# Attention outputs formed with channels on the partitions, from probabilities divided beforehand, in the FFN phases of a Macaron block

## The chip, the cores and the metric

The kernel runs on one core of one Trainium2 chip. The time is device microseconds of one execution; of the kernel before it is the median of three runs, 2437.93 us (2436.02 to 2438.91). The profile is of one further execution.

## The reference, cut to what matters

The input x is (4, 1024, 128). A transformer with local attention ("FFN", two layers) stands before and after a 16-head attention with binary weights; each enters the residual stream with factor 0.5. The change touches the local attention of the FFN, which runs in both FFN phases:

```python
def local_attention(q, k, v):            # 8 heads of 64 channels, windows of 64 tokens
    ...                                  # each window looks at itself and the one before
    sim = jnp.einsum('bhwid,bhwjd->bhwij', bq, bk)
    sim = jnp.where(mask, -jnp.finfo(sim.dtype).max, sim)
    attn = jax.nn.softmax(sim, axis=-1)
    out = jnp.einsum('bhwij,bhwjd->bhwid', attn, bv)
    return out.reshape(b, h, n, d)

def _layer(x, wqkv, ...):
    h = shift_token(x)
    qkv = h @ wqkv                       # then l2norm, scales, rotary_xpos on q and k
    o = local_attention(q, k, v)
    x = x + o @ wo
    h = shift_token(x)                   # then layer norm
    a, g = jnp.split(h @ w1 + b1, 2, axis=-1)
    x = x + (a * jax.nn.gelu(g)) @ w2 + b2
```

Everything in the FFN is float32.

## The kernel before

The program is a row of phases: setup, FFN (f0), projections, 16-head attention, output, layer norm, FFN (f1), store. `ffn_phase` (from L372) is called twice. It works on tiles of 128 tokens; a tile holds these tokens of all four batches, b = 0 to 3. There are 2 layers x 8 tiles, 16 tiles per phase.

The loop is a software pipeline over three tiles: a turn (L593 on TensorE, L742 on ScalarE, L897 on VectorE, L971 on GpSimd) does the end of tile f (output projection, layer norm, gated FFN), the attention of tile n, and the start of tile x (q, k and v). A phase has one turn with x alone, one with n and x, 14 with all three (8 in the loop of layer 0, 6 in that of layer 1), one with n and f, one with f alone. Each engine carries out its turn in the order written there, and waits on semaphores. A turn has four parts, parted by blank lines in the code; the text calls them quarters. TensorE begins each with a projection of q and k (L492): of batch 3 of tile n in the first, of batches 0, 1, 2 of tile x in the others.

One batch of a tile goes this way. TensorE projects q and k into banks 0 and 1 (L492) and v into bank 6 (L499). ScalarE squares (L676), VectorE multiplies by the rotary tables (L829, L834) and sums the squares (L840), GpSimd adds the two parts of the rotation (L956), clips the sums (L962) and, after the logarithm and the exponential of ScalarE (L690, L693), normalises (L968). TensorE turns q and k (L507), ScalarE evicts them (L701), TensorE forms mask and scores (L515, L522), VectorE finds the row maximum and adds its negative (L845, L849), ScalarE exponentiates (L706), in place in `rot`. TensorE turns the probabilities (L532), ScalarE evicts them to `probsT` (L711).

Then come the outputs (L543): the turned probabilities are the stationary operand and v the moving one, with a 65th column of ones in v, so that tokens come out on the partitions and the sum of the probabilities beside them. VectorE takes the reciprocal of that sum (L857) and multiplies (L860, into `o`), TensorE turns `o` with four turns (L552, `turn_outputs`), ScalarE evicts it to `oT` (L717), and the next tile's turn projects it out (L559).

Two windows of 64 tokens make 128 rows of a tile; each of the 16 matmuls of a batch (8 heads x 2 windows) has 64 stationary columns and writes to one half of the partitions, the windows in turn.

Turned q and k, scores, turned probabilities, outputs and turned outputs of one batch all use the same two banks, `pair(b)`: banks 2 and 3 for even b, 4 and 5 for odd b. So the turn of q and k of a batch waits (`ot_evicted`, L505) until the outputs of the batch two before it are evicted. The residual sum is on VectorE (L869, a copy of one column, and L872), the token shift on ScalarE (L724, L725), and TensorE's centring matmul (L565) waits for it. ScalarE loads the table for the gelu before the first gelu of a turn (L739), and that for exponential and logarithm after the third (L787).

Of the kernel before, what the change touches and what calls it, by code (L numbers as in the profile page):

```python
# [371 lines left out]
def ffn_phase(nc, m, name):  # L372
    ctx = ExitStack()
    with ctx:
# [3 lines left out]
        def sem(n):  # L378
# [15 lines left out]
        v_cur = [sb(f"v_cur{b}", [P, FH, FD + 1]) for b in range(B)]  # L394
        v_mix = [sb(f"v_mix{b}", [P, FH, FD + 1]) for b in range(B)]
        rden = sb("rden", [P, B, FH])
        o = [sb(f"o{i}", [P, INNER]) for i in range(2)]
# [13 lines left out]
                 "max_ready", "shift_ready", "p_ready", "pt_ready", "pt_evicted", "pv_ready", "rd_ready",  # L411
                 "o_ready", "ot_ready", "ot_evicted")
        (qk_ready, v_ready, sq_ready, ss_ready, ssc_ready, rn_log, rn_ready,
         rot_done, add_done, k_ready, tr_ready, qk_evicted, v_evicted, s_ready,
         max_ready, shift_ready, p_ready, pt_ready, pt_evicted, pv_ready, rd_ready,
         o_ready, ot_ready, ot_evicted) = [sem(s) for s in per_b]
# [64 lines left out]
        def _(pe):  # L481
            for s in (qk_ready, v_ready, tr_ready, s_ready, pt_ready, pv_ready, ot_ready):
                pe.sem_inc(s, B)
# [45 lines left out]
            def turn_probs(n, b):  # L529
                pe.wait_ge(p_ready, n.cur(b))  # L530
# [5 lines left out]
            def outputs(n, b):  # L536
# [3 lines left out]
                pe.wait_ge(vprev_done[b], n.copied())  # L540
                for h in range(FH):
                    for w in range(2):
                        last = nc.tensor.matmul(  # L543
                            pair(b)[WIN * w:WIN * (w + 1), h // 4, (h % 4) * (FD + 1):(h % 4 + 1) * (FD + 1)],
                            probsT[b % 2][:, h, WIN * w:WIN * (w + 1)], (v_cur if w else v_mix)[b][:, h, :],
                            start=True, stop=True)
                last.then_inc(pv_ready, 1)

            def turn_outputs(n, b):
                pe.wait_ge(o_ready, n.cur(b))  # L550
                for i in range(4):
                    last = nc.tensor.transpose(pair(b)[:, 0, i * P:(i + 1) * P], o[b % 2][:, i * P:(i + 1) * P], m.ident[:, :])  # L552
                last.then_inc(ot_ready, 1)
# [39 lines left out]
            def turn(n, f, x):  # L593
                if n:
                    project_qk(n, 3)
                    turn_qk(n, 1)
                    turn_probs(n, 0)
                if f:
                    project_out(f)
                if n:  # L600
                    scores(n, 1)
                    outputs(n, 0)
                    project_v(n, 3)
                    turn_outputs(n, 0)
                if f:
                    centre(f)

                if x:
                    project_qk(x, 0)
                if n:  # L610
                    turn_qk(n, 2)
                    turn_probs(n, 1)
                if f:
                    variance(f, n)
                if n:
                    scores(n, 2)
                    outputs(n, 1)
# [4 lines left out]
                if n:  # L622
                    turn_outputs(n, 1)
# [7 lines left out]
                if n:  # L631
                    turn_qk(n, 3)
                    turn_probs(n, 2)
# [1093 lines left out]
```

## Time and profile before

| | us |
|---|---|
| median of 3 runs | 2437.93 |
| the profiled execution | 2444.11 |
| its span | 2441.1 |
| TensorE busy (matmuls) | 2267.7 |
| VectorE busy | 1802.2 |
| ScalarE busy | 1502.4 |
| GpSimd busy | 769.5 |

A row of the timeline shows when a group of instructions starts and how long it lasts to its modelled end; where TensorE works back to back, the distance between two starts is the price of the first. A float32 matmul shows as two records. A row of the windows gives the busy time of TensorE's matmuls, its weight loads (PEld), VectorE (DVE), ScalarE (ACT) and GpSimd (POOL), in this order. "Idle before" is the engine's idle time ahead of the row and what ended it.

### The profile page before, as it was taken

Reading aid. Unit: us, or ns where it says so; the run is one execution under the profiler, and the core shown is the slowest. Engines: PE = TensorE matmul, PEld = TensorE weight load, DVE = VectorE, ACT = ScalarE, POOL = GpSimd, SP = SyncE. Lnnn points to the kernel's source line nnn. Section 1 sums busy time; section 2 is a strip of 40 time slices with the busy share of each in tenths; the row PEclk is TensorE's granted clock in tenths of the full one; section 3 lists DMA queues with packets and bytes.
Section 4 is the critical chain, followed back from the end, with each engine's and each line's share of the span. In section 5 each row is a group of like instructions: output and inputs, shape, how many; then the busy total and the mean of one; then the engine's idle time right before and its main releaser. Section 6 shows DMA issues by size and latency. Waiting matters only on the chain. (4 is left out here: it accounts for less than half of the span.)

```text
span 2441.1 us, 49236 instructions
## 1 busy us (share of the span) xinstructions
PE 2267.7 (93%) x17324; PEld 1078.4 (44%) x17324; DVE 1802.2 (74%) x2550; ACT 1502.4 (62%) x1989; POOL 769.5 (32%) x692
## 2 busy tenths in 40 slices
PE   3899999999998879999999999997999999999996
PEld 2455555555555312222222222223555555555553
DVE  3677677677775489989989899925767777777773
ACT  2466666666665416767767677775666666666663
POOL 2534333343442350212112113004434434433430
PEclk9999999999999869999999999998999999999998
DMA  5221111111110160211211111002111111111111
GB/s 128 50 45 41 40 40 41 42 40 41 41 42 19 47 147 5 54 30 36 51 30 39 48 30 44 14 1 47 38 45 42 39 43 41 41 40 41 41 31 35
DMA packets 156681, 104.53 MB, mean 43 GB/s; under 512 B 105255, under 2 KB 132177, under 8 KB 154257
## 3 DMA queue, kind: packets, MB, share of 16 engines
q1 hardware_dynamic: 122000, 72.32, 12.6%
q0 software_dynamic: 32656, 29.30, 5.3%
q10 hardware_dynamic: 1904, 1.31, 0.2%
q8 instruction: 74, 1.21, 0.2%
q14 instruction: 47, 0.38, 0.1%
HBM read 34.68 MB, written 8.65 MB: 18 GB/s over the span
## 5 line engine op out<-in xcount | busy, mean ns | idle before, releaser
L1474 DVE TENSOR_REDUCE att_neg_half<-psum 128x1 f32<-128x512 f32 x1024 | 655.2, 685 | 32.2 <-PE psum L1375 30.1
L1449 ACT ACTIVATE att_probs<-psum 128x1024 f32<-128x1024 f32 x512 | 496.0, 1021 | 246.0 <-PE psum L1398 244.3
L956 POOL TENSOR_TENSOR f_rot<-f_rot 128x1024 f32<-128x1024 f32 x128 | 302.2, 2361 | 556.3 <-DVE f_rot L834 556.3
L829 DVE TENSOR_TENSOR f_rot<-psum,tab 128x1024 f32<-128x1024 f32 x128 | 156.8, 1225 | 270.9 <-ACT f_sq L676 201.1
L968 POOL TENSOR_TENSOR f_rot<-f_rot,f_rnorm 128x1024 f32<-128x1024 f32 x128 | 243.6, 1903 | 283.8 <-ACT f_rnorm L693 283.8
L1398 PE MATMUL psum<-Q,K 96*128 96x512 bf16 x1024 | 272.8, 389 | 11.3 <-issue 10.7
L492 PE MATMUL psum<-wqkv,f_hT 128*128 128x512 f32 (+1 forms) x512 | 252.1, 616 | 33.0 <-DMA f_hT<-xs 16.5
L1409 PE MATMUL psum<-att_probs,att_vq 128*9 128x512 f32 x2048 | 271.9, 603 | 0.6 <-ACT att_probs L1449 0.6
L1375 PE MATMUL psum<-Km,Qm 32*128 32x512 bf16 x704 | 167.4, 409 | 15.0 <-DVE psum L1506 13.1
L706 ACT ACTIVATE f_rot<-f_rot 128x1024 f32<-128x1024 f32 x128 | 135.3, 1057 | 70.5 <-DVE f_rot L849 69.8
L834 DVE TENSOR_TENSOR f_rot<-psum,tab 128x512 f32<-128x512 f32 x256 | 163.7, 681 | 0.0
L882 DVE SCALAR_TENSOR_TENSOR f_u<-psum,b_all,f_u 114x512 f32<-114x512 f32 x96 | 71.8, 748 | 122.0 <-ACT f_u L739 122.0
L849 DVE TENSOR_TENSOR f_rot<-psum,f_neg_max 128x1024 f32<-128x1024 f32 x128 | 156.8, 1225 | 4.3
L845 DVE TENSOR_REDUCE f_neg_max<-psum 128x8 f32<-128x1024 f32 x128 | 155.5, 1215 | 0.0
L840 DVE TENSOR_REDUCE f_ss<-f_sq 128x16 f32<-128x1024 f32 x128 | 154.7, 1209 | 0.0
L492 PEld LDWEIGHTS psum<-wqkv,f_hT 128*128 128x128 f32 x512 | 94.1, 195 | 136.4 <-issue 119.0
L507 PEld LDWEIGHTS psum<-ident,f_rot 128*128 128x128 f32 x1024 | 121.4, 143 | 69.1 <-issue 65.2
L543 PE MATMUL psum<-f_v_mix,f_probsT 128*64 128x65 f32 x2048 | 146.8, 224 | 2.2 <-ACT f_probsT L711 2.2
L739 ACT ACTIVATE f_u<-psum,b_all 114x512 f32<-114x512 f32 x96 | 66.0, 688 | 131.1 <-PE psum L582 130.8
L543 PE MATMUL psum<-f_v_cur,f_probsT 128*64 128x65 f32 x2048 | 146.7, 224 | 0.0
L1375 PEld LDWEIGHTS psum<-Km,Qm 32*128 32x128 bf16 x704 | 37.5, 91 | 246.1 <-DVE att_neg_half L1474 226.1
L1398 PEld LDWEIGHTS psum<-Q,K 96*128 96x128 bf16 x1024 | 81.7, 99 | 138.1 <-issue 52.8
(149 smaller groups left out, 3723.6 us busy)
## 6 DMA issues: line engine op xcount, KB each, us to landing
f_v_mix<-f_v_cur SPq DMA_DIRECT2D x256, 130.0 KB, 2.2
f_qkT<-f_qkT SPq DMA_DIRECT2D x128, 128.0 KB, 2.3
Q<-qk_parts POOLq DMA_DIRECT2D x16, 576.0 KB, 2.3
K<-qk_parts POOLq DMA_DIRECT2D x48, 192.0 KB, 8.7
f_hT<-xs SPq DMA_DIRECT2D x128, 64.0 KB, 2.1
qk_parts<-prj_parts SPq DMA_DIRECT2D x16, 256.0 KB, 4.7
Qm<-qk_parts POOLq DMA_DIRECT2D x40, 64.0 KB, 2.2
Km<-qk_parts POOLq DMA_DIRECT2D x80, 32.0 KB, 2.4
```

The source lines that it names most:

```text
L492: last = nc.tensor.matmul(qk_pair[:, i, :], hT[:, b, :], m.wqkv[:, bass.ds(n.l, 1), i * INNER:(i + 1) * INNER].rearrange("p a n -> p (a n) ...
L543: last = nc.tensor.matmul(pair(b)[WIN * w:WIN * (w + 1), h // 4, (h % 4) * (FD + 1):(h % 4 + 1) * (FD + 1)], probsT[b % 2][:, h, WIN * w:W ...
L829: nc.vector.tensor_tensor(rot[b][:, :].rearrange("p (q h d) -> p q h d", q=2, h=FH), qk, one, ALU.mult)
L834: last = nc.vector.tensor_tensor(dst[:, :, :, 32 * i:32 * i + 32], qk[:, :, :, 32 - 32 * i:64 - 32 * i], two[:, :, :, 32 * i:32 * i + 32], ...
L849: nc.vector.tensor_tensor(rot[b][:, :].rearrange("p (j a n) -> p a j n", j=PAIRS, a=2), pair(b).rearrange("p a (j n) -> p a j n", j=PAIRS) ...
L956: nc.gpsimd.tensor_tensor(rot[b][:, :], rot[b][:, :], rot2[b % 2][:, :], ALU.add).then_inc(add_done, 1)
L968: nc.gpsimd.tensor_tensor(qk, qk, rnorm[:, b, :].unsqueeze(2).broadcast_to([P, 2 * FH, FD]), ALU.mult).then_inc(k_ready, 1)
L1375: last = nc.tensor.matmul(bank[:, :], Qm[q.slot(ahead)][rows, qt * P:(qt + 1) * P], Km[q.slot(ahead)][rows, kc * 512:(kc + 1) * 512], star ...
L1398: last = nc.tensor.matmul(e_slot(e)[:, h % 2, :], K[q.slot()][:, h, kt * P:(kt + 1) * P], Q[q.slot()][:, h, qc * 512:(qc + 1) * 512], star ...
L1409: last = nc.tensor.matmul(O[32 * h:32 * h + DH + 1, :], vq[q.slot(ahead)][:, kt, h, :], probs[u % 2][:, h, :], start=kt == 0, stop=kt == N ...
L1449: nc.scalar.activation(probs[u % 2][:, 2 * e:2 * e + 2, :], e_slot(e), ACT.Exp, scale=float(DH) ** -0.5).then_inc(e_done, 1)
L1474: last = nc.vector.tensor_reduce(neg_half[:, q.slot(ahead), row, kc:kc + 1], bank[:, :], AX.X, ALU.max, negate=True)
```

## The change

The sum of the probabilities is no longer a column of the outputs. VectorE sums them right after the exponential (`denominators`: a reduction and a reciprocal), GpSimd multiplies them in place (`normalise_probs`), and TensorE turns the divided probabilities. In the output matmuls the operands are exchanged: v is stationary and the turned probabilities move, so channels come out on the partitions, two heads in the two halves. `turn_outputs`, the division and the tile `o` go; ScalarE evicts the outputs straight to `oT`. `v_cur` and `v_mix` have 64 columns per head. The order of the turn is changed on every engine.

```diff
             def turn_probs(n, b):
-                pe.wait_ge(p_ready, n.cur(b))
+                pe.wait_ge(pn_ready, n.cur(b))
...
                 for h in range(FH):
+                    half = slice(FD * (h % 2), FD * (h % 2) + FD)
                     for w in range(2):
+                        o = (h // 2) * P + WIN * w
                         last = nc.tensor.matmul(
-                            pair(b)[WIN * w:WIN * (w + 1), h // 4, (h % 4) * (FD + 1):(h % 4 + 1) * (FD + 1)],
-                            probsT[b % 2][:, h, WIN * w:WIN * (w + 1)], (v_cur if w else v_mix)[b][:, h, :],
+                            pair(b)[half, 0, o:o + WIN],
+                            (v_cur if w else v_mix)[b][:, h, :], probsT[b % 2][:, h, WIN * w:WIN * (w + 1)],
                             start=True, stop=True)
                 last.then_inc(pv_ready, 1)
-
-            def turn_outputs(n, b):
-                pe.wait_ge(o_ready, n.cur(b))
-                for i in range(4):
-                    last = nc.tensor.transpose(pair(b)[:, 0, i * P:(i + 1) * P], o[b % 2][:, i * P:(i + 1) * P], m.ident[:, :])
-                last.then_inc(ot_ready, 1)
...
             def evict_outputs(n, b):
-                act.wait_ge(ot_ready, n.cur(b))
+                act.wait_ge(pv_ready, n.cur(b))
...
-            def divide(n, b):
...
+            def denominators(n, b):
+                dve.wait_ge(p_ready, n.cur(b))
+                nc.vector.tensor_reduce(den[:, b, :], rot[b][:, :].rearrange("p (h n) -> p h n", h=FH),
+                                        AX.X, ALU.add).then_inc(den_ready, 1)
+                dve.wait_ge(den_ready, n.cur(b))
+                dve.wait_ge(pn_ready, n.prev(b))
+                nc.vector.reciprocal(rden[:, b, :], den[:, b, :]).then_inc(rd_ready, 1)
...
             def turn(n, f, x):
                 if n:
+                    denominators(n, 0)
                     rotate(n, 3)
                     sums(n, 3)
                 if f:
                     add_attention(f)
                 if n:
-                    divide(n, 0)
                     maximum(n, 1)
...
+            def normalise_probs(n, b):
+                pool.wait_ge(rd_ready, n.cur(b))
+                p = rot[b][:, :].rearrange("p (h n) -> p h n", h=FH)
+                nc.gpsimd.tensor_tensor(p, p, rden[:, b, :].unsqueeze(2).broadcast_to([P, FH, P]),
+                                        ALU.mult).then_inc(pn_ready, 1)
+
             def turn(n, f, x):
                 if n:
+                    normalise_probs(n, 0)
                     normalise(n, 2)
                     add(n, 3)
                     clip(n, 3)
```

In the other quarters VectorE's `denominators` and GpSimd's `normalise_probs` of batches 1, 2, 3 likewise stand first.

TensorE, start of the loop's first quarter, before (`f0_rot1` is batch 1's q and k, `f0_rot0` batch 0's probabilities; the wait for `f0_h2_staged` is the centring's):

```order
L507 MATMUL psum<-ident,f0_rot1 128x128 x7
L530 REGISTER_ALU
L532 MATMUL psum<-ident,f0_rot0 128x128 [waits f0_p_ready]
L532 MATMUL psum<-ident,f0_rot0 128x128 x7
L556 ISA
L557 REGISTER_ALU [waits f0_ot_evicted]
L559 MATMUL psum<-f0_oT,w_all 128x512 [waits f0_out_done]
L559 MATMUL psum<-f0_oT,w_all 128x512 x3
L515 ISA [waits f0_qk_evicted]
L515 MATMUL psum<-mask,ident_b 128x512 x2
L522 MATMUL psum<-f0_qkT1 64x128 x16
L539 ISA [waits f0_v_evicted,f0_pt_evicted]
```

The same place on TensorE now, from the output projection on:

```order
L556 MATMUL psum<-f0_oT,w_all 128x512 x3
L515 ISA [waits f0_qk_evicted]
L515 MATMUL psum<-mask,ident_b 128x512 x2
L522 MATMUL psum<-f0_qkT1 64x128 x16
L530 REGISTER_ALU
L532 MATMUL psum<-ident,f0_rot0 128x128 [waits f0_pn_ready]
L532 MATMUL psum<-ident,f0_rot0 128x128 x7
L499 ISA [waits f0_v_evicted]
L499 MATMUL psum<-wqkv,f0_hT 128x512
L561 REGISTER_ALU
L562 MATMUL psum<-f0_h2,centre 128x512 [waits f0_h2_staged]
L539 ISA [waits f0_v_evicted,f0_pt_evicted]
```

The turn of the probabilities has moved behind the scores, and the outputs behind the centring.

TensorE, start of the second quarter from the turn of batch 2's q and k (`f0_rot2`) to its scores (`f0_qkT2`), before:

```order
L507 MATMUL psum<-ident,f0_rot2 128x128 x7
L532 MATMUL psum<-ident,f0_rot1 128x128 [waits f0_p_ready]
L532 MATMUL psum<-ident,f0_rot1 128x128 x7
L570 REGISTER_ALU
L572 MATMUL psum<-f0_hn,mean_ones 128x512 [waits f0_csq_ready,f0_v_evicted]
L515 MATMUL psum<-mask,ident_b 128x512 [waits f0_qk_evicted]
L515 MATMUL psum<-mask,ident_b 128x512
L522 MATMUL psum<-f0_qkT2 64x128 x16
```

And now, on to the V projection that stands before the outputs:

```order
L507 MATMUL psum<-ident,f0_rot2 128x128 x7
L567 REGISTER_ALU
L569 MATMUL psum<-f0_hn,mean_ones 128x512 [waits f0_csq_ready,f0_v_evicted]
L515 MATMUL psum<-mask,ident_b 128x512 [waits f0_qk_evicted]
L515 MATMUL psum<-mask,ident_b 128x512
L522 MATMUL psum<-f0_qkT2 64x128 x16
L532 MATMUL psum<-ident,f0_rot1 128x128 [waits f0_pn_ready]
L532 MATMUL psum<-ident,f0_rot1 128x128 x7
L499 ISA [waits f0_v_evicted,f0_lv_ready]
L499 MATMUL psum<-wqkv,f0_hT 128x512
```

Only the variance stands between the turn and the mask, and only the V projection between the turn of the probabilities and the outputs.

ScalarE, third quarter to the start of the fourth, before (`f0_u` is the gelu, `f0_oT` the eviction of the outputs, `f0_rot3` the exponential):

```order
L701 ACTIVATE f0_qkT3<-psum 128x8x128
L711 ACTIVATE f0_probsT0<-psum 128x1024
L738 REGISTER_ALU
L739 ACTIVATE f0_u<-psum,b1_all 114x512
L738 REGISTER_ALU
L739 ACTIVATE f0_u<-psum,b1_all 114x512
L717 ACTIVATE f0_oT<-psum 128x4x128
L787 ACT_TABLE_LOAD
L706 ACTIVATE f0_rot3<-f0_rot3 128x1024
L690 ACTIVATE f0_log_ss<-f0_ssc 128x16
```

And now:

```order
L703 ACTIVATE f0_probsT0<-psum 128x1024
L730 REGISTER_ALU
L731 ACTIVATE f0_u<-psum,b1_all 114x512
L782 ACT_TABLE_LOAD
L698 ACTIVATE f0_rot3<-f0_rot3 128x1024
L682 ACTIVATE f0_log_ss<-f0_ssc 128x16
L684 REGISTER_ALU
L685 ACTIVATE f0_rnorm<-f0_log_ss 128x16
L709 ACTIVATE f0_oT<-psum 128x4x128
```

The eviction of the outputs has moved from before the table load to behind the exponential and the norms. In the first quarter of ScalarE's turn the token shift now stands before the eviction of batch 0's probabilities instead of behind it, and in all but the fourth the eviction of the outputs comes behind the exponential; batch 3's outputs are evicted first thing in the next turn.

## Rows read from the trace of the kernel before

**Rows 1.** Page, busy time, share of the span and instructions of each engine.

```profile
PE 2267.7 (93%) x17324; PEld 1078.4 (44%) x17324; DVE 1802.2 (74%) x2550; ACT 1502.4 (62%) x1989; POOL 769.5 (32%) x692
```

**Rows 2.** Windows, one turn by quarters: length, busy time (instructions), granted clock, DMA.

```profile
391.31:403.50 12.19, 12.12 (x103) 7.14 (x104) 9.24 (x12) 6.43 (x11) 3.77 (x4) 1.00 0.19 43
403.50:414.30 10.80, 10.33 (x100) 6.26 (x98) 8.19 (x10) 7.50 (x12) 5.44 (x4) 1.00 0.27 61
414.30:425.09 10.79, 10.32 (x99) 6.29 (x98) 7.09 (x11) 6.69 (x8) 3.05 (x3) 1.00 0.21 49
425.09:436.60 11.51, 11.32 (x102) 6.62 (x101) 7.88 (x10) 8.29 (x14) 5.60 (x4) 1.00 0.05 12
sum 45.29, PE 44.08 PEld 26.31 DVE 32.41 ACT 28.91 POOL 17.86; mean PE 11.02 PEld 6.58 DVE 8.10 ACT 7.23 POOL 4.46
```

**Rows 3.** Timeline of TensorE in that turn: start us, us, instruction, [idle before].

```profile
400.95 1.13 PE L499 MATMUL psum<-wqkv,f_hT 128*128 x2
402.14 0.66 PE L552 MATMUL psum<-ident,f_o 128*128 128x128 f32 x4
...
410.46 1.13 PE L499 MATMUL psum<-wqkv,f_hT 128*128 x2
412.06 0.66 PE L552 MATMUL psum<-ident,f_o 128*128 128x128 f32 x4 [0.47 <-DVE f_o L860]
...
416.01 1.04 PE L507 MATMUL psum<-ident,f_rot 128*128 128x128 f32 x8
416.89 1.04 PE L532 MATMUL psum<-ident,f_rot 128*128 128x128 f32 x8
418.40 1.11 PE L580 MATMUL psum<-f_hn,w_all 128*114 128x512 f32 x2 [0.47 <-DVE f_u L882]
...
424.66 0.60 PE L552 MATMUL psum<-ident,f_o 128*128 128x128 f32 x4
...
434.64 1.12 PE L499 MATMUL psum<-wqkv,f_hT 128*128 x2
435.75 0.66 PE L552 MATMUL psum<-ident,f_o 128*128 128x128 f32 x4
```

**Rows 4.** Groups by line: busy us, mean ns of one | idle before.

```profile
L968 POOL TENSOR_TENSOR f_rot<-f_rot,f_rnorm 128x1024 f32<-128x1024 f32 x128 | 243.6, 1903 | 283.8 <-ACT f_rnorm L693 283.8
...
L840 DVE TENSOR_REDUCE f_ss<-f_sq 128x16 f32<-128x1024 f32 x128 | 154.7, 1209 | 0.0
...
L857 DVE RECIPROCAL f_rden<-psum 128x8 f32<-128x8 f32 x128 | 25.9, 202 | 22.6 <-PE psum L543 22.6
```

**Rows 5.** Timeline of TensorE, scores of batch 1 and first output of batch 0.

```profile
398.83 1.10 PE L522 MATMUL psum<-f_qkT 64*64 64x128 f32 x32
399.87 0.27 PE L543 MATMUL psum<-f_v_mix,f_probsT 128*64 128x65 f32 x1
```

**Rows 6.** GpSimd's addition, VectorE's column copy and residual sum; all such copies (min/median/max ns).

```profile
397.76 2.35 POOL L956 TENSOR_TENSOR f_rot<-f_rot 128x1024 f32<-128x1024 f32 x1 [5.71 <-DVE f_rot L834]
...
398.72 1.42 DVE L869 COPY f_x<-f_x 128x4 f32<-128x4 f32 x1
...
400.38 0.69 DVE L872 TENSOR_TENSOR f_x<-psum,xs 128x512 f32<-128x512 f32 x1 [0.25 <-DVE f_x L869]
...
L869 DVE COPY f_x<-f_x x32: 161/1418/1425, 126.8 to 2401.6; 128x4 f32<-128x4 f32 x32
```

**Rows 7.** Timeline of ScalarE: token shift, eviction of probabilities, third gelu and after.

```profile
401.75 0.63 ACT L725 ACTIVATE f_h<-f_x 64x512 f32<-64x512 f32 x1
...
407.32 1.03 ACT L711 ACTIVATE f_probsT<-psum 128x1024 f32<-128x1024 f32 x1
...
424.86 0.69 ACT L739 ACTIVATE f_u<-psum,b_all 114x512 f32<-114x512 f32 x1 [3.76 <-PE psum L582]
425.44 0.59 ACT L717 ACTIVATE f_oT<-psum 128x512 f32<-128x512 f32 x1
426.05 1.28 ACT L787 ACT_TABLE_LOAD   x1
...
428.77 1.02 ACT L676 ACTIVATE f_sq<-psum 128x1024 f32<-128x1024 f32 x1
```

More of the change, by code:

```diff
@@ L393, in ffn_phase @@
         probsT = [sb(f"probsT{i}", [P, FH, P]) for i in range(2)]
-        v_cur = [sb(f"v_cur{b}", [P, FH, FD + 1]) for b in range(B)]
-        v_mix = [sb(f"v_mix{b}", [P, FH, FD + 1]) for b in range(B)]
+        v_cur = [sb(f"v_cur{b}", [P, FH, FD]) for b in range(B)]
+        v_mix = [sb(f"v_mix{b}", [P, FH, FD]) for b in range(B)]
         rden = sb("rden", [P, B, FH])
-        o = [sb(f"o{i}", [P, INNER]) for i in range(2)]
+        den = sb("den", [P, B, FH])
         oT = sb("oT", [P, 4, B, P])
@@ L481, in _ @@
         def _(pe):
-            for s in (qk_ready, v_ready, tr_ready, s_ready, pt_ready, pv_ready, ot_ready):
+            for s in (qk_ready, v_ready, tr_ready, s_ready, pt_ready, pv_ready):
                 pe.sem_inc(s, B)
@@ L601, in turn @@
                     scores(n, 1)
-                    outputs(n, 0)
+                    turn_probs(n, 0)
                     project_v(n, 3)
-                    turn_outputs(n, 0)
                 if f:
                     centre(f)
+                if n:
+                    outputs(n, 0)
                 if x:
@@ L616, in turn @@
                     scores(n, 2)
-                    outputs(n, 1)
+                    turn_probs(n, 1)
                 if x:
@@ L622, in turn @@
                 if n:
-                    turn_outputs(n, 1)
+                    outputs(n, 1)
                 if f:
@@ L637, in turn @@
                     scores(n, 3)
-                    outputs(n, 2)
+                    turn_probs(n, 2)
                 if f:
@@ L641, in turn @@
                 if n:
-                    turn_outputs(n, 2)
+                    outputs(n, 2)
                 if x:
@@ L650, in turn @@
                     project_v(x, 1)
+                    scores(x, 0)
                 if n:
@@ L779, in turn @@
                     evict_qk(n, 3)
+                if f:
+                    gelu(f, 1, n is None)
+                if n:
                     evict_probs(n, 2)
                 if f:
[L782 removed]
                     gelu(f, 2, n is None)
[L784 to L785 removed]
                 if f and n:
@@ L810, in _ @@
         def _(dve):
-            for s in (ss_ready, rot_done, max_ready, shift_ready, rd_ready, o_ready):
+            for s in (ss_ready, rot_done, max_ready, shift_ready, den_ready, rd_ready):
                 dve.sem_inc(s, B)
@@ L943, in _ @@
         def _(pool):
-            for s in (add_done, ssc_ready, k_ready):
+            for s in (add_done, ssc_ready, k_ready, pn_ready):
                 pool.sem_inc(s, B)
```

63 lines of the change are left out of this document (27 added, 36 removed).

## The prediction, made before the changed kernel ran

> **What bounds the kernel now.** I read the page first: TensorE is busy 93% of the span [rows 1]. Then I cut one full turn of the FFN loop into its four quarters [rows 2]: 45.29 us, TensorE busy 44.08 of it at full granted clock, VectorE 32.41, ScalarE 28.91, GpSimd 17.86. So TensorE, which works in program order, sets the pace, and the others have room. Last, I read TensorE's timeline in that turn, start to start, for the places where it stands [rows 3]. A pass of 512 float32 columns takes 0.43 us (four from the quarter's start at 414.30 to 416.01), eight turns 0.88 (416.01 to 416.89), four turns of outputs 0.43 (424.66 to the quarter's start at 425.09). Against these prices it stands 0.33, 0.74 and 0.25 us behind a V projection (0.86) before three of the four turns of outputs, which wait for VectorE's division, and 0.63 before the gated matmul at 418.40. That is nearly all: there is little slack on TensorE to sell, and what matters is whether the new order feeds it as well.
>
> There are 28 such full turns (8 and 6 trips of the loop in each of two FFN phases), and four more with attention but without one of the other two tiles. The rest of the program is untouched.
>
> **What goes.** Per turn four turns of outputs, 4 x 0.43 = 1.72 us, and the waits before them, 0.33 + 0.74 + 0.25 = 1.32: together 3.04 us of TensorE time. On VectorE a reciprocal (0.20) and a multiplication of 512 columns go and a sum over 1024 columns and a reciprocal come. The sum has the form of the sums of squares, 1.21 us [rows 4]. VectorE pays about 0.5 us more in each quarter, on 32.41 in 45.29: cover enough.
>
> **The output matmuls.** Still 16 matmuls, each two records in the trace (32 for 16 scores), 64 columns where there were 65. But neighbours in the program now go to the same half of the array, where before they alternated. What this costs no row shows directly. If both halves keep working side by side it is nothing (1.08 us per batch, 399.87 to 400.95 [rows 3, 5]). If the second half had to wait its place in program order, three of four passes would stand alone: 25 slots of about 0.057 us instead of 16, about +0.45 us per batch; with no overlap at all 32 slots, +0.8. The nearest row is that of the scores: 32 passes of 128 columns (0.11 us alone, as a turn) in 1.04 us, from 398.83 to 399.87 [rows 5]. Taken one after another they are 3.5 us, two at a time 1.75, four at a time 0.87. The quarters of the array therefore run ahead of the program's order, although there too the second pass of each matmul stands before the next quarter's first. I take nothing, and keep +0.45 as a rival.
>
> The Trainium skill says otherwise ("TensorE: Matmul & The Clock Gate", Part 3, the mechanism): matmuls start and end strictly in program order. By that rule the scores row would be 1.75 us and not 1.04, so this trace speaks against it; the sum by the rule would be the rival's.
>
> **The new link.** A batch's probabilities now go ScalarE exponential, VectorE sum and reciprocal, GpSimd multiplication, TensorE turn. The multiplication has the shape of GpSimd's normalisation, 1.90 us; the upper bound is the addition, 2.35 [rows 4, 6]. So 1.21 + 0.20 + 1.90 + hops is 3.5 us more before the turn of probabilities, which has moved behind the next scores in three quarters and behind scores of the next tile in the fourth. Tightest in the second quarter, where I find GpSimd done about 0.8 us before TensorE comes; in the others 3 us or more. GpSimd has 4 x 1.9 = 7.6 us more on 17.86. Cost: nothing; if that 0.8 goes, some tenths per turn.
>
> **Waits that come.** Each is an order on one engine, walked with the durations of before.
> 1. *Fourth quarter, turn of the next tile's q and k.* It needs the two banks of batch 2's outputs, so their eviction. Before, ScalarE evicted them ahead of the table load (425.44, load at 426.05). Now the eviction stands behind the load, the exponential and the norms [rows 7]. From the third gelu at 424.86 to the end of the norms at 428.77 is 3.91; less the eviction that stood there (0.61), plus one at the end (0.59), plus 0.2 before the gelu and 0.06 after: 4.15 us after the third gated matmul. TensorE has only outputs (1.08) and a projection (1.80): it stands 1.3 us. Nothing else can fill it.
> 2. *First quarter, centring.* It waits for the shifted tokens, these for the residual sum on VectorE, that for the copy of one column. The copy takes 1.42 us where 0.16 is its least; it starts at 398.72 during GpSimd's addition (397.76 + 2.35 = 400.11) and ends with it at 400.14 [rows 6]. That remains. Centring could start 0.06 after the shift (401.75 + 0.63 = 402.38 [rows 7]), 11.1 us into the quarter; I take 0.4 off, as the exponential stands less in the way of the squares: 10.7. Before, outputs (1.08) and their turn stood in front; now TensorE is there at 402.14 - 391.31 - 1.08 - 0.33 = 9.4. It stands 1.3 us; nothing if the copy were free, 1.7 if nothing is gained ahead of it.
> 3. *Evictions with too little in front.* An eviction of 1024 columns (1.03 [rows 7]) with hops is 1.28 us. In the second quarter the scores now have only the variance (0.86) between them and the turn that they need, and the outputs of batches 1 and 3 only a V projection (0.86). Each stands 0.42: 1.26 per turn.
> 4. *Third quarter, second gated matmul.* The turn of probabilities (0.88) that stood before it is gone; the 0.63 wait could become 1.51. The gelu starts a little earlier, with no eviction of outputs before the exponential: I take 1.1, so +0.47.
> 5. Smaller: outputs of batch 0, now behind the token shift on ScalarE (0.17), and batch 2's turn of q and k behind the eviction of batch 0's outputs (0.15): 0.32.
>
> Together 1.3 + 1.3 + 1.26 + 0.47 + 0.32 = 4.65 per turn, against 3.04 gained: +1.6 us. Over 28 turns +45; the four others lack matmuls to cover the longer link and I give them 2 us each: +8. **Sum +53 us.** The profiled execution took 2444.1 (span 2441.1), 6.2 above the median shown, 2437.9. So 2497 for a profiled one and 2491 for the median.
>
> **Rivals.**
> *Faster, the waits mostly hidden.* If the copy slips in front of the addition, the shift is early and waits 2 and 5 go; if the engines' phases shift so that the gelu also comes sooner, 4 goes: 4.65 - 1.3 - 0.32 - 0.47 = 2.56 against 3.04, -0.5 per turn, about 2425. With all waits gone, the floor is -3.04 x 28, near 2350. Against it: all 32 copies but few take 1.42, and wait 1 depends on no phase. 15%.
> *No change,* the terms cancelling: 5%.
> *Slower still, the array's halves in order:* +0.45 x 4 on each turn, 32 turns: +58 on top, about 2545. For it, that neighbours now share a half; against it, the scores. 12%.
> *Slower, the reciprocal held like the copy.* It now reads SBUF and not PSUM; if it waits for a GpSimd instruction, up to 1.2 us each (1.42 less 0.20). VectorE would come to 32.4 + 2 + 4.8 plus four waits of about 1.1 for the exponential, 43.6 of a turn of 46.9: it decides only where it delays the copy in the first quarter. I add 0.5 per turn: about 2505. For it, the copy; against it, GpSimd's next instruction is the one that waits for this reciprocal, so it mostly stands idle then. 8%.
> The Trainium skill has the reason ("SBUF — State Buffer", two separate sides): VectorE in a two-port mode and GpSimd take one shared port pair for a whole instruction each. The 1.42 us copy agrees; that a reciprocal uses such a mode, no page states and no run here shows.
> *As summed:* 60%.
>
> **The numbers.** 2491 us. The forecast's own terms are good to about 1 us per turn, 2460 to 2525. The range for 8 in 10 takes in the mild form of the faster rival and the array in order: 2425 to 2545. A measurement of this kernel tells 0.2% (5 us) from no change. Faster 0.16 (the first rival and a share of the forecast's tail), same 0.05, slower 0.79.
>
> **What would show it.** Right: a turn near 46.9 us; TensorE waiting for the eviction of outputs before the fourth quarter's turn of q and k, for the shifted tokens before centring, for evictions of 1024 columns before scores and outputs; the copy again at 1.4 us; 16 outputs in 1.0 to 1.1 us. Wrong: no wait before the fourth quarter's turn of q and k, or centring without one; outputs in 1.5 us or more; a reciprocal of 1 us; a turn of probabilities that waits for GpSimd; a granted clock below 1.00 in the quarters.

## The result, and the profile after

The changed kernel takes 2486.68 us (median of 4 runs, 2483.39 to 2495.22), the kernel before 2438.09 (4 runs, 2436.02 to 2438.91): ratio 1.0206, 95% interval 1.018 to 1.0232. It is slower by 48.6 us; 2491 was forecast. The profiled execution took 2483.39 us, its span 2481.3, 40.2 more than the span before.

The page's busy times, against [rows 1]: TensorE's matmuls are 41 us fewer, VectorE 84 and GpSimd 234 more.

```profile
PE 2226.3 (90%) x16812; PEld 1016.5 (41%) x16812; DVE 1885.8 (76%) x2550; ACT 1510.5 (61%) x1989; POOL 1003.0 (40%) x820
```

Where the 40.2 us lie is read by cutting the span where a turn's first projection of q and k starts. These are windows of before: the turn with n and x, the 14 full turns, and the last two turns (n and f, f alone), all of the first FFN phase, then the 14 full turns and the end of the second. Columns as in [rows 2].

```profile
82.50:119.06 36.56, 32.12 (x370) 20.60 (x368) 27.14 (x33) 20.56 (x32) 18.65 (x14) 1.00 0.23 52
119.06:754.14 635.08, 619.59 (x5573) 368.20 (x5573) 459.56 (x555) 405.57 (x591) 254.13 (x169) 1.00 0.18 41
754.14:825.53 71.39, 55.18 (x370) 28.31 (x369) 27.50 (x36) 31.10 (x41) 5.70 (x5) 0.88 0.03 8
...
1723.65:2359.60 635.95, 618.95 (x5573) 368.15 (x5573) 459.56 (x555) 405.72 (x591) 254.13 (x169) 1.00 0.18 41
2359.60:2441.10 81.50, 57.78 (x402) 31.04 (x400) 32.38 (x44) 31.07 (x40) 5.66 (x4) 0.90 0.12 33
```

The same windows of the changed kernel:

```profile
80.92:120.20 39.28, 31.89 (x354) 20.03 (x352) 31.40 (x34) 21.23 (x32) 26.57 (x18) 0.96 0.21 48
120.20:778.26 658.06, 603.64 (x5351) 339.98 (x5348) 496.26 (x555) 408.80 (x590) 355.83 (x224) 1.00 0.17 39
778.26:845.20 66.94, 51.26 (x355) 26.53 (x353) 28.18 (x35) 31.21 (x41) 13.87 (x9) 0.92 0.04 9
...
1743.10:2403.10 660.00, 604.00 (x5351) 339.81 (x5348) 498.37 (x555) 408.80 (x590) 355.85 (x224) 1.00 0.17 39
2403.10:2481.30 78.20, 55.07 (x387) 29.91 (x384) 33.07 (x43) 31.19 (x40) 13.84 (x8) 0.90 0.13 34
```

The 28 full turns are 22.98 + 24.05 = 47.0 us longer, 1.68 a turn. In the first phase TensorE works 1.14 us less a turn (619.59 - 603.64, over 14) and stands 2.78 more. The turns with n and x became 2.7 and 2.05 us longer; the last two turns of each phase became shorter, by 4.45 and 3.3; the rest of the program took 3.9 us less.

One full turn of layer 0 by quarters, to set beside [rows 2], and then one of layer 1:

```profile
406.03:419.20 13.17, 11.89 (x99) 6.57 (x99) 9.37 (x10) 6.47 (x11) 6.34 (x4) 1.00 0.18 40
419.20:430.01 10.81, 10.21 (x98) 5.79 (x96) 7.92 (x9) 7.49 (x12) 6.29 (x4) 1.00 0.31 70
430.01:441.08 11.07, 9.99 (x95) 5.72 (x93) 8.99 (x11) 7.43 (x10) 6.33 (x4) 1.00 0.12 26
441.08:453.49 12.41, 11.07 (x99) 6.19 (x97) 8.60 (x10) 7.68 (x13) 6.29 (x4) 1.00 0.09 21
...
641.17:652.96 11.79, 11.78 (x101) 6.57 (x99) 8.55 (x11) 7.25 (x12) 6.31 (x4) 1.00 0.20 44
```

Layer 0 is at 47.46 us a turn against 45.29. In layer 1 the first quarter takes 11.77 to 11.79 in seven of the twelve turns (45.7 us a turn) and 13.04 to 13.84 in the other five (46.93 to 47.75). TensorE's timeline of the layer-0 turn (start, length, instruction, idle time before it and what ended it) names the waits:

```profile
416.85 1.13 PE L562 MATMUL psum<-f_h,centre 128*128 128x512 f32 x2 [1.18 <-ACT f_h L717]
...
423.29 0.61 PE L515 MATMUL psum<-mask,ident_b 128*128 x2 [0.35 <-ACT f_qkT L693]
427.07 0.34 PE L546 MATMUL psum<-f_probsT,f_v_mix 128*64 128x64 f32 x4 [0.25 <-ACT f_probsT L703]
431.72 1.04 PE L507 MATMUL psum<-ident,f_rot 128*128 128x128 f32 x8
433.84 1.11 PE L577 MATMUL psum<-f_hn,w_all 128*114 128x512 f32 x2 [1.08 <-DVE f_u L874]
444.09 1.09 PE L507 MATMUL psum<-ident,f_rot 128*128 128x128 f32 x8 [1.02 <-ACT f_oT L709]
452.22 0.34 PE L546 MATMUL psum<-f_probsT,f_v_mix 128*64 128x64 f32 x4 [0.25 <-ACT f_probsT L703]
```

They are the waits foretold: centring for the shift, scores (L515 is their mask) and outputs for evictions, the second gated matmul for VectorE's gate, the fourth quarter's turn of q and k for the eviction of outputs. No turn of probabilities (L532) is among them.

### The profile page after: what moved, and what is told of

Same layout as the page of the kernel before. It is cut to its first block and busy times, and to the rows that moved or that the text cites. A ratio compares the mean times of both kernels' runs of the same rounds, so it can differ in the third digit from the quotient of the medians.

```text
span 2481.3 us, 48424 instructions
## 1 busy us (share of the span) xinstructions
PE 2226.3 (90%) x16812; PEld 1016.5 (41%) x16812; DVE 1885.8 (76%) x2550; ACT 1510.5 (61%) x1989; POOL 1003.0 (40%) x820
## 5 line engine op out<-in xcount | busy, mean ns | idle before, releaser
L968 POOL TENSOR_TENSOR f_rot<-f_rot,f_rden 128x1024 f32<-128x1024 f32 x128 | 242.8, 1897 | 658.3 <-DVE f_rden L854 658.3
L850 DVE TENSOR_REDUCE f_den<-f_rot 128x8 f32<-128x1024 f32 x128 | 156.1, 1220 | 206.1 <-ACT f_rot L698 206.1
L492 PE MATMUL psum<-wqkv,f_hT 128*128 128x512 f32 (+1 forms) x512 | 259.0, 629 | 30.1 <-DMA f_hT<-xs 16.5
L703 ACT ACTIVATE f_probsT<-psum 128x1024 f32<-128x1024 f32 x128 | 131.1, 1024 | 184.8 <-PE psum L532 184.1
L546 PEld LDWEIGHTS psum<-f_probsT,f_v_mix 128*64 128x64 f32 x2048 | 119.3, 137 | 124.4 <-ACT f_probsT L703 99.7
L507 PE MATMUL psum<-ident,f_rot 128*128 128x128 f32 x1024 | 136.8, 277 | 34.1 <-ACT f_oT L709 33.8
L1084 POOL DMA_DIRECT2D Qm<-qk_parts x40 | 24.1, 602 | 353.4 <-DVE att_neg_half L1480 348.7
L507 PEld LDWEIGHTS psum<-ident,f_rot 128*128 128x128 f32 x1024 | 115.3, 142 | 118.1 <-ACT f_oT L709 62.8
L546 PE MATMUL psum<-f_probsT,f_v_mix 128*64 128x64 f32 x2048 | 140.0, 232 | 24.4 <-ACT f_probsT L703 22.4
L668 ACT ACTIVATE f_sq<-psum 128x1024 f32<-128x1024 f32 x128 | 130.7, 1021 | 44.8 <-PE psum L492 44.6
```

The source lines that it names most:

```text
L492: last = nc.tensor.matmul(qk_pair[:, i, :], hT[:, b, :], m.wqkv[:, bass.ds(n.l, 1), i * INNER:(i + 1) * INNER].rearrange("p a n -> p (a n) ...
L507: last = nc.tensor.transpose(pair(b)[:, i // 4, (i % 4) * P:(i % 4 + 1) * P], rot[b][:, i * P:(i + 1) * P], m.ident[:, :])
L546: last = nc.tensor.matmul(pair(b)[half, 0, o:o + WIN], (v_cur if w else v_mix)[b][:, h, :], probsT[b % 2][:, h, WIN * w:WIN * (w + 1)], st ...
L968: nc.gpsimd.tensor_tensor(p, p, rden[:, b, :].unsqueeze(2).broadcast_to([P, FH, P]), ALU.mult).then_inc(pn_ready, 1)
```

## The experiments

Line numbers in the rows are each kernel's own. "After" is the changed kernel; ratios are to the kernel before, with 95% intervals. Beside the three groups of runs the kernel before took 2441.3 to 2442.3 us, against 2438.1 beside after; so differences of a few microseconds to after are read from turns and not from medians.

**copy_first.** VectorE copies the column at the start of its turn.

```diff
             def turn(n, f, x):
+                if f:
+                    column_before(f)
                 if n:
                     denominators(n, 0)
```

`column_before` is the copy with its waits, taken out of `add_attention`.

> The changed kernel with one edit: VectorE's copy of one column of x1 (L861) stands at the start of its turn, ahead of the sum of batch 0's probabilities, where GpSimd is still idle, and not behind the rotation of batch 3, where GpSimd's addition runs. Theory A (in the held turns the copy holds the residual sum, the shift and so the centring matmul): the copy takes 0.16 us in every turn, the centring waits at most 0.3 us in place of 1.35, the first quarter of a layer-0 turn goes from 13.17 to about 11.8, and with some 10 held turns in each phase the time is about 2487 - 2 x 10 x 1.35 = 2460 us. Rival B (the centring waits for the shift because ScalarE's queue is late there, not for the copy): the copy is short but the centring still waits over 0.9 us, and the time stays within 5 us of 2487. Rival C (given back: the wait turns up at the next link, the variance or the scores of the second quarter): the first quarter falls, the second or fourth grows by as much, time over 2478.

Measured: 2454.09 us, 1.0048 (1.0034 to 1.0062), 33 us less than after. All copies (lengths in ns, min/median/max):

```profile
L860 DVE COPY f_x<-f_x x32: 158/160/174, 121.1 to 2410.6; 128x4 f32<-128x4 f32 x32
```

The window of a layer-0 turn's first quarter:

```profile
396.23:407.79 11.56, 11.56 (x99) 6.65 (x99) 8.01 (x9) 6.55 (x11) 6.33 (x4) 1.00 0.20 45
```

TensorE's timeline in it:

```profile
404.84 1.02 PE L499 MATMUL psum<-wqkv,f_hT 128*128 x2
405.70 1.02 PE L562 MATMUL psum<-f_h,centre 128*128 128x512 f32 x2
406.65 0.34 PE L546 MATMUL psum<-f_probsT,f_v_mix 128*64 128x64 f32 x4
```

The copy takes 0.16 us, centring follows the V projection without a wait, and the quarter falls from 13.17 to 11.56 with TensorE busy all through. The copy's hold, the time that it stands behind GpSimd's addition, is what the changed order pays for here.

**evict_first.** ScalarE evicts batch 2's outputs right behind the table load.

```diff
                 if n:
+                    evict_outputs(n, 2)
                     exponentials(n, 3)
                 if x:
                     norms(x, 1)
-                if n:
-                    evict_outputs(n, 2)
```

> The changed kernel with one edit: in the third quarter ScalarE evicts the outputs of batch 2 right behind the table load, ahead of the exponential of batch 3 and the norms of batch 1. Theory A (the turn of q and k of x's batch 0 waits for that eviction, 1.2 us in every full turn): the wait goes to under 0.2, the fourth quarter falls from 12.4 to about 11.3, 28 full turns give 28 x 1.1 = 31 us, time about 2456 us. Rival B (the exponential, now 0.6 us later, makes the turn of batch 3's probabilities wait instead): the fourth quarter stays above 12.1 with a wait of TensorE for GpSimd's product at its end, time over 2475. Rival C (the eviction itself is late because the outputs are late): the wait stays at 1.2, time within 5 us of 2487.

Measured: 2480.14 us, 1.0145 (1.0113 to 1.0177): 7 us less, not 31. The wait went and the fourth quarter fell as expected; the first grew, and the 28 full turns together are only 11.7 us shorter. Windows of a first and a fourth quarter:

```profile
403.33:416.86 13.53, 11.88 (x98) 6.57 (x98) 9.73 (x10) 7.09 (x12) 6.28 (x4) 1.00 0.17 39
438.75:449.97 11.22, 10.86 (x100) 6.27 (x97) 8.47 (x10) 7.11 (x12) 6.28 (x4) 1.00 0.10 23
```

GpSimd's addition and VectorE's copy in that first quarter, from the timeline:

```profile
409.84 2.36 POOL L949 TENSOR_TENSOR f_rot<-f_rot 128x1024 f32<-128x1024 f32 x1
...
410.42 1.80 DVE L860 COPY f_x<-f_x 128x4 f32<-128x4 f32 x1
```

The copy now meets the addition earlier in it and is held 1.80 us, in after 1.42. In layer 1 the first quarters are long too, 13.47 to 13.72 in all full turns, but there the copy takes 0.29 us in all but each phase's first. Another instruction of VectorE is held instead, the second sum into X, and TensorE waits 1.72 us before the first quarter's turn of q and k:

```profile
586.33 2.32 DVE L886 SCALAR_TENSOR_TENSOR X<-xs,X  x1 [0.21 <-DVE xs L880]
...
592.67 1.09 PE L507 MATMUL psum<-ident,f_rot 128*128 128x128 f32 x8 [1.72 <-ACT f_oT L709]
```

None of the three theories had either.

**shift_later.** Batch 0's outputs, and the eviction that they need, ahead of centring and shift.

```diff
-                if f:
-                    centre(f)
                 if n:
                     outputs(n, 0)
+                if f:
+                    centre(f)
...
                 if n:
                     evict_qk(n, 1)
+                    evict_probs(n, 0)
                 if f:
                     shift_tokens(f)
                 if n:
-                    evict_probs(n, 0)
                     norms(n, 3)
```

> The changed kernel with one edit in two places of the first quarter: ScalarE evicts batch 0's turned probabilities ahead of the token shift, and TensorE forms batch 0's outputs ahead of the centring. Theory A (the centring's wait of 1.35 us in the held turns is empty time that 1.0 us of output matmuls can fill): the wait falls to about 0.4 (eviction 1.02 us ahead of the shift, outputs 1.0 us ahead of the centring), the first quarter of a layer-0 turn from 13.17 to about 12.3, of a layer-1 turn unchanged; 10 held turns in each phase give 2 x 10 x 0.9 = 18 us, time about 2469 us. Rival B (the outputs then wait for their eviction, and the shift behind it is late by the same): first quarter within 0.3 of 13.17, time within 6 us of 2487.

Measured: 2480.13 us, 1.014 (1.0105 to 1.0174). In layer 0 the first quarter fell to 12.23 and the third, with a shorter wait for the gate, to 10.69, but the second rose to 11.27, since batch 2's turn of q and k then waits for the eviction of batch 0's outputs: 46.59 us a turn. Layer 1, at 46.5, gained nothing on the mean. TensorE in the second quarter:

```profile
415.12 1.07 PE L507 MATMUL psum<-ident,f_rot 128*128 128x128 f32 x8 [0.49 <-ACT f_oT L709]
```

**all_three.** The three edits together.

> The changed kernel with all three edits: copy at the start of VectorE's turn, eviction of batch 2's outputs behind the table load, batch 0's outputs and the eviction of its probabilities ahead of centring and shift. Theory A (these are waits of different places of the chain and add up): a full turn loses 1.1 in the fourth quarter and 1.35 to 1.6 in the first where it was held, and about 0.3 (the outputs' own wait) where it was not: about 44.8 us a turn, 28 x 1.1 + 20 x 1.4 + 8 x 0.3 = 61 us less, time about 2426 us, under the 2438 of the kernel before. Rival C (the sum is bound by another engine, VectorE with 76% busy first, and what one edit gives another takes back): a turn stays over 45.3 and the time over 2440.

Measured: 2468.05 us, 1.0098 (1.0067 to 1.013). The gains do not add up; rival C's number came true. Layer 0 stands at 45.36, its second quarter at 11.27 as in shift_later; but five full turns of layer 1 in each phase at 46.98, their first quarters at 14.2. There VectorE's second sum into X takes 2.32 us, where before it took 1.00. Whether that or VectorE's load is the cause, the next two tell.

**evict_copy.** The copy and the eviction, without the later shift.

> The changed kernel with two edits: the copy at the start of VectorE's turn and the eviction of batch 2's outputs behind the table load. Theory A (what an earlier fourth quarter loses in the next first quarter is what VectorE operations with both ends in SBUF lose to GpSimd's addition: with the eviction alone the copy, in layer 1 also the second sum into X, which was 2.32 us there against 1.92 without the edit): layer-0 turns have no such operation left, so both gains stand, 45.85 - 1.2 = 44.65 us a turn; layer-1 turns still have the sum into X and come to about 46.8. Against the copy alone (2454): -1.2 x 16 + 1.1 x 12 = -6, about 2448 us. Rival B (the eviction's gain is lost whatever the copy does, since another engine sets the turn): layer-0 turns stay at 45.8. Rival D (layer 1's loss is of the later shift and not of the sum into X): layer-1 turns come to 44.5 too, time about 2420.

Measured: 2439.14 us, 0.999 (0.9976 to 1.0005). Layer 0 takes 44.60 a turn: both gains stand. Layer 1 takes 46.16 in five turns of six. VectorE and GpSimd at the end of a layer-1 turn, and TensorE in the next:

```profile
566.24 2.36 POOL L953 TENSOR_TENSOR f_rot<-f_rot 128x1024 f32<-128x1024 f32 x1
...
566.83 2.32 DVE L888 SCALAR_TENSOR_TENSOR X<-xs,X  x1 [0.21 <-DVE xs L882]
569.07 1.21 DVE L838 TENSOR_REDUCE f_neg_max<-psum 128x8 f32<-128x1024 f32 x1
...
573.17 1.09 PE L507 MATMUL psum<-ident,f_rot 128*128 128x128 f32 x8 [1.72 <-ACT f_oT L709]
```

The sum into X reads and writes SBUF like the copy and is held by the same addition; the row maximum behind it is late, with it the exponential, and the eviction behind that on ScalarE.

**evict_copy_sum_late.** The same, and the sum into X at the end of VectorE's turn.

```diff
                 if x:
                     maximum(x, 0)
+                if f:
+                    add_residual(f)
```

`add_residual` is the second sum with its waits, taken out of `add_gated`.

> The same two edits and a third: layer 1's second sum into X goes behind the row maximum of x's batch 0, to the end of VectorE's turn, where GpSimd's addition is over. Theory A (port): that sum takes 0.70 us in place of 2.32, the row maximum and the exponential behind it are earlier by 1.6, and layer-1 turns come to about 44.5 like those of layer 0: time about 2448 - 12 x 2.3 = 2420 us, under the 2438 of the kernel before. Rival B (the sum isn't what holds layer 1): the layer-1 turns stay over 46.5, time over 2440.

Measured: 2420.54 us, 0.9921 (0.9901 to 0.9941). The same stretch of VectorE, and TensorE's wait gone:

```profile
566.86 0.68 DVE L890 SCALAR_TENSOR_TENSOR X<-xs,X  x1
...
569.26 1.10 PE L507 MATMUL psum<-ident,f_rot 128*128 128x128 f32 x8
```

**all_moves.** Besides, in the second quarter ScalarE evicts batch 1's outputs ahead of batch 2's exponential.

```diff
                 if n:
-                    exponentials(n, 2)
                     evict_outputs(n, 1)
+                    exponentials(n, 2)
```

> The three edits and a fourth: in the second quarter ScalarE evicts batch 1's outputs ahead of batch 2's exponential and not behind it; it stands idle 0.56 us there. Theory A (the second gated matmul waits through VectorE's gate for the first gelu, which stands on ScalarE behind exponential, eviction and table load): gelu 0.57 earlier, the wait from 1.08 to about 0.5, third quarter from 11.08 to 10.5 and 10.8 to 10.25, 28 x 0.55 = 15 us, about 2405 us. Rival B (the gelu waits for the gated matmul itself): wait unchanged, time as without the edit.

Measured: 2405.09 us, 0.9855 (0.9839 to 0.9872): faster than both kernels. Two of TensorE's remaining waits in a layer-0 turn of 44.16 us, the second the shorter wait for the gate (two more, of 0.25, are before outputs):

```profile
402.60 0.61 PE L515 MATMUL psum<-mask,ident_b 128*128 x2 [0.38 <-ACT f_qkT L693]
...
412.67 1.11 PE L577 MATMUL psum<-f_hn,w_all 128*114 128x512 f32 x2 [0.60 <-DVE f_u L875]
```

**before_copy_first.** The kernel before with its copy first.

> The kernel before with one edit: VectorE's copy of one column (L869) at the start of its turn. Theory A (in the old order four matmul turns of outputs stood ahead of the centring and the shift was never late, so the copy's 1.42 us were hidden): the copy falls to 0.16 us and the time stays within 4 us of 2438. Rival B (the copy's hold cost the kernel before something as well, through the division and the row maximum behind it on VectorE): up to 1.2 us a turn, 28 x 1.2 = 34 us less, about 2405 us.

Measured: 2443.42 us, 1.0011 (1.0001 to 1.0021). A turn stays at 45.28, though every copy is short:

```profile
L868 DVE COPY f_x<-f_x x32: 159/160/172, 121.6 to 2398.1; 128x4 f32<-128x4 f32 x32
```

So the held copy cost nothing in the old order, and the gain of copy_first is a debt that the change had made.

**no_link.** Work kept, the wait for the division taken away.

```diff
-                pe.wait_ge(pn_ready, n.cur(b))
+                pe.wait_ge(p_ready, n.cur(b))
...
-                nc.gpsimd.tensor_tensor(p, p, rden[:, b, :].unsqueeze(2).broadcast_to([P, FH, P]),
+                nc.gpsimd.tensor_tensor(aside[:, :].rearrange("p (h n) -> p h n", h=FH), p, rden[:, b, :].unsqueeze(2).broadcast_to([P, FH, P]),
```

> The changed kernel without the new link and with all its work: the turn of the probabilities waits for the exponential alone, VectorE sums and GpSimd divides as before, but into a tile that nothing reads, so the outputs come from undivided probabilities. Theory A (the link of sum, reciprocal and GpSimd's product is over 0.9 us or more ahead of TensorE in every quarter of a full turn, so it costs nothing there; in the last turn with n and f, where TensorE waits 2.1 us for GpSimd's product, it costs that): a turn keeps its quarters within 0.1 us, time 2487 less 2 x 2 us, 2480 to 2487 us. Rival B (part of the +1.6 us of a turn is the link): the second quarter falls by 0.3 or more and the time to 2470 or under.

Measured: 2478.95 us, 1.0147 (1.0119 to 1.0174). A layer-0 turn is 47.57, no shorter than with the link, and the full turns together are 3 us longer; the 8 us less lie outside them. The turn with n and f does become shorter, by 3.2 us in each phase (38.79 against 820.24 - 778.26 = 41.98):

```profile
784.58:823.37 38.79, 32.63 (x325) 19.44 (x322) 23.14 (x28) 24.66 (x31) 13.84 (x8) 1.00 0.06 15
```

2.15 us of it is idle time of TensorE, the link's wait there; the other 1.04 is busy time, at a granted clock of 1.00 in place of 0.96.

**halves_in_turn.** Output matmuls on the two halves alternately.

```diff
-                for h in range(FH):
-                    half = slice(FD * (h % 2), FD * (h % 2) + FD)
-                    for w in range(2):
+                for k in range(2 * FH):
+                    w = k // 2 % 2
+                    h = k // 4 * 2 + k % 2
+                    for half in [slice(FD * (h % 2), FD * (h % 2) + FD)]:
```

> The changed kernel with the 16 output matmuls of a batch in another order: each writes to the other half of the partitions than the one before it. Theory A (matmuls on the two halves run side by side in the order of the change too, 1.04 us a batch from the trace): 1.0 to 1.05 us a batch, time within 5 us of 2487. Rival B (a matmul waits for the one before it on the same half, so half of the pairs run one behind the other): 0.4 us less a batch, 64 x 2 x 0.4 = 51 us where it isn't hidden, time 2440 to 2465 us.

Measured: 2479.66 us, 1.0143 (1.0116 to 1.017), a turn of 47.40 against 47.46. First group of a batch's outputs and the next projection:

```profile
417.85 0.34 PE L547 MATMUL psum<-f_probsT,f_v_mix 128*64 128x64 f32 x4
...
418.93 1.98 PE L492 MATMUL psum<-wqkv,f_hT 128*128 x4
```

1.08 us to the projection against 1.13 (418.07 to 419.20) in the order of the change: the order is worth 0.05 us a batch, not 0.45. (The full turns together are 7.6 us shorter than after's, mostly in layer 1, where the copy is free in ten of twelve turns here.) Why the order costs so little is seen in after's own rows:

```profile
418.07 0.34 PE L546 MATMUL psum<-f_probsT,f_v_mix 128*64 128x64 f32 x4
418.23 0.30 PE L546 MATMUL psum<-f_probsT,f_v_cur 128*64 128x64 f32 x4
```

The program has `v_mix` and `v_cur` of one head, then of the next; a matmul is two records. That four records of `v_mix` start before the first of `v_cur` means that the next head's matmul, on the other half, started ahead of its place: the halves ran side by side.

**moves_no_division.** The kernel all_moves without sums, reciprocals and products.

```diff
-                    denominators(n, 0)
...
-                    normalise_probs(n, 0)
```

> The kernel with the four moves (2405 us) without the division: VectorE's sums and reciprocals and GpSimd's products are left out, and the turn of the probabilities waits for the exponential; the outputs are those of undivided probabilities. VectorE loses 1.42 and GpSimd 1.90 us a batch. Theory A (with the three held operations moved, neither engine sets a wait of TensorE in a full turn; the four links of the last turns gain some 2 us each): 2395 to 2405 us, 44.0 us a turn. Rival B (VectorE's load still sets the turn somewhere): a turn of 43.4 or less, time under 2388. Rival C (GpSimd's addition, earlier without the product ahead of it, meets other VectorE operations): a turn of 44.5 or more, time over 2415.

Measured: 2393.24 us, 0.9796 (0.9764 to 0.9829). A turn is 44.12 against 44.16 with the division, TensorE's busy time in it the same, 42.58. The profiled execution is 20.3 us shorter than that of all_moves; 3.3 of them lie in the 28 full turns, 7.5 in the turns with n and f, where no link is left to wait for (and the granted clock was 1.00, not 0.95, in the first phase), and 8.3 in the turns with f alone, whose instructions are the same and whose granted clock was higher (0.86 against 0.71 in the first phase). Windows of one turn, summed:

```profile
sum 44.12, PE 42.58 PEld 24.48 DVE 29.42 ACT 29.03 POOL 17.91; mean PE 10.65 PEld 6.12 DVE 7.35 ACT 7.26 POOL 4.48
```

## Why the prediction was right, and which of its terms were not

**The direction and the mean of a full turn held; that they agree so closely is in part luck.** The forecast was +1.6 us a turn and +45 over 28; measured are 1.68 and 47.0. But no turn has this size: most of layer 0's cost about 2.17 more, seven of layer 1's 0.13 to 0.46, the other five 1.05 to 2.4. And the forecast's 53 us has 8 for the four turns at a phase's ends, which with the rest of the program took 6.8 less.

**Its waits, term by term**, in the layer-0 turn, counted from start to start as the forecast did. (1) Fourth quarter, forecast 1.3: the quarter takes 12.41, and 11.22 in evict_first, where this wait is gone, so 1.19. (2) Centring, forecast 1.3: the V projection starts at 414.64, and 416.85 - 414.64 - 0.86 = 1.35; copy_first showed that the hold is its cause. (3) Three evictions, forecast 3 x 0.42: the scores stand 423.29 - 421.92 - 0.86 = 0.51 behind the variance, the outputs 427.07 - 425.79 - 0.86 = 0.42 and 452.22 - 450.95 - 0.86 = 0.41 behind a V projection; no run took these away. (4) Second gated matmul, forecast a wait of 1.1, +0.47: 433.84 - 431.72 - 0.88 = 1.24, +0.61; all_moves showed that it runs through ScalarE's order. (5) Outputs of batch 0, forecast 0.17: 418.07 - 416.85 - 0.95 = 0.27, the 0.95 from copy_first, where this wait went with the copy's hold; batch 2's turn of q and k, forecast 0.15, has no wait. Together 1.19 + 1.35 + 1.34 + 0.61 + 0.27 = 4.76 against 4.65.

**What cost nothing, or nearly so, as forecast:** the order of the output matmuls (halves_in_turn), the link in full turns (no_link), and, in the kernel with the moves, the load on VectorE and GpSimd (moves_no_division). What the load does in the changed kernel itself, where GpSimd's addition holds the copy and the sum into X, was not tried apart. The slots that the forecast gave for halves in order come to 9 x 0.057 = 0.51 us a batch and not 0.45; with 0.05 measured neither matters. The reciprocal was never held, 128 of them at 202 to 204 ns, but GpSimd stood idle for at least 2.3 us before each product, which waits for it, so it was not put to the test:

```profile
L854 DVE RECIPROCAL f_rden<-f_den 128x8 f32<-128x8 f32 x128 | 26.0, 203 | 11.7
...
L968 POOL TENSOR_TENSOR f_rot<-f_rot,f_rden 128x1024 f32<-128x1024 f32 x128 | 242.8, 1897 | 658.3 <-DVE f_rden L854 658.3
```

**Two terms were mis-sized.** The first is the step that said "That remains" of the held copy. It remained in layer 0; in layer 1 it is a matter of which instruction starts first. In one of these turns VectorE's copy starts with GpSimd's addition and is free; in the turn before, it starts 0.02 us behind it and is held:

```profile
648.00 2.39 POOL L950 TENSOR_TENSOR f_rot<-f_rot 128x1024 f32<-128x1024 f32 x1
...
648.00 0.16 DVE L861 COPY f_x<-f_x 128x4 f32<-128x4 f32 x1
```

```profile
600.25 2.37 POOL L950 TENSOR_TENSOR f_rot<-f_rot 128x1024 f32<-128x1024 f32 x1
...
600.27 2.37 DVE L861 COPY f_x<-f_x 128x4 f32<-128x4 f32 x1
```

The rival in which the copy slips in front thus came true in seven turns of layer 1 (45.70 us against 45.43 before in the first phase), while layer 0 cost more than summed: +2.17, where the measured waits less the 3.04 gained give 1.72. The 0.45 between them are small prices that changed: behind output matmuls a projection takes 1.82 (419.20 to 421.02) where it took 1.71 (403.50 to 405.21), a turn of probabilities 0.93 and not 0.88, a batch's outputs 1.13 and not 1.08; against them, the turns of outputs that went had cost up to 0.50 and not 0.43.

The second is "the four others ... 2 us each". The turns with n and x fit, +2.7 and +2.05, the first at a granted clock of 0.96 against 1.00. The last two of a phase came out 4.45 and 3.3 us shorter, and more than half of that, 2.53 and 1.78, lies in the turn with f alone, which the change leaves as it was. This turn in the first phase, before and then after:

```profile
798.04:825.53 27.49, 20.12 (x30) 7.03 (x31) 5.08 (x7) 7.80 (x11) 0.04 (x1) 0.72 0.00 0
```

```profile
820.24:845.20 24.96, 17.59 (x30) 6.39 (x31) 5.08 (x7) 6.55 (x10) 0.04 (x1) 0.86 0.00 0
```

TensorE stands idle 7.37 us in both; what differs is its busy time, with the granted clock, 0.72 and 0.86. Over all runs this turn takes 23.3 to 28.0 us, so this part is not to be credited to the change.

The turn with n and f is 1.9 and 1.5 us shorter (43.90 and 43.44 before). Here no other tile covers the longer link, as the forecast said, and TensorE waits 2.14 us for GpSimd's product. What the forecast left out is that the turns of outputs and the waits for them, which it had counted as a gain in the full turns, go here too: TensorE is idle 8.31 us and not 8.84 in the first phase, though the 2.14 are new. One wait that went (before), and the new one (after):

```profile
796.24 1.11 PE L552 MATMUL psum<-ident,f_o 128*128 128x128 f32 x4 [1.04 <-DVE f_o L860]
```

```profile
815.31 1.09 PE L532 MATMUL psum<-ident,f_rot 128*128 128x128 f32 x8 [2.14 <-POOL f_rot L968]
```

The 3.9 us less in the rest of the program, whose code is the same, are no more than executions differ by: over all runs the stretch between the two FFN phases takes 859.2 to 866.1 us, and what stands ahead of the first turn with n and x 80.9 to 82.7.

**Where the gain went.** The change does free TensorE time, and with waits moved out of the way it shows: 44.16 against 45.29 a turn. What turned this into a loss of 48 us is where the new order put three things: an eviction behind a table load, another behind an exponential, and a copy that no longer had enough matmuls in front of its consumer; with them moved, and the sum into X that the first move drew further into the hold, the same operations take 2405 us. Moving the copy alone gave the old order nothing (before_copy_first). Moving the sum into X was not tried there; it takes 1.00 us before and 0.68 free, so by that difference some 0.3 us in each of twelve turns is an estimate of what it could give.

## What to carry to other kernels

Count what stands in front of each waiting matmul before and after a reordering: removing work from the bounding engine also removes the cover of waits that were free. When a long instruction of one engine holds short ones of another, an edit that moves either by half a microsecond can lengthen or remove a hold elsewhere, so look at every instruction of that kind, not only at the one that is late, and put it where the other engine is idle.

## What the runs showed of the hardware

The hold strikes not only the small copy (0.16 us free, up to 2.37 held) but also the sum into X (0.68 free, 1.92 in the changed kernel, 2.32 in evict_first, all_three and evict_copy). The held copy ends with GpSimd's addition: in evict_first 409.84 + 2.36 = 412.20 and 410.42 + 1.80 = 412.22. The held sum ends 0.55 us behind it: in evict_copy 566.24 + 2.36 = 568.60 and 566.83 + 2.32 = 569.15. The Trainium skill ("SBUF — State Buffer", SBUF: two separate sides) says of the shared port pair that whichever engine starts first has it for the whole instruction, and names VectorE operations with two SBUF inputs among those that need it; the copy at 648.00, the sum into X at 566.83, and both instructions once moved (0.16 and 0.68 us) agree.

GpSimd's product with a broadcast second operand takes 1.90 us, its addition of two full operands 2.36, for the same 1024 columns. Output matmuls on the two halves of the partitions start out of the program's order and run side by side (the rows at 418.07 and 418.23).
